# A graph kernel's second edge scatter: three more waits of GpSimd in each piece of 17 transfers

**Profile.** How to read it: one execution, slowest core, us unless ns; L and a number is a source line. 1 busy time by engine, 2 the same in 40 slices (tenths; PEclk the granted TensorE clock), 3 DMA queues, 4 the chain that set the end, 5 groups by cost and what they waited for, 6 DMA issues and landing times.

```text
span 4908.5 us, 56344 instructions
## 1 busy us (share of the span) xinstructions
PE 2935.0 (60%) x14794; PEld 1820.9 (37%) x14794; DVE 3365.4 (69%) x5316; ACT 1563.7 (32%) x5020; POOL 3403.7 (69%) x3420
## 2 busy tenths in 40 slices
PE   0030000002777777776888888888877777777768
PEld 0020000001222222223666666666654444444445
DVE  9969910003555555554999999999987777787762
ACT  0000000001333333332333333333325555555552
POOL 0777777777777777777777777777607777777760
PEclk9999999999999999998999999999989999999986
DMA  5021000002434443446111111111005555555572
GB/s 206 7 45 27 5 7 7 7 7 54 109 108 108 108 108 108 108 108 84 31 29 31 30 30 30 30 30 28 27 24 154 157 157 156 157 156 153 157 132 51
DMA packets 341989, 377.32 MB, mean 77 GB/s; under 512 B 211574, under 2 KB 261944, under 8 KB 341560
## 3 DMA queue, kind: packets, MB, share of 16 engines
q0 software_dynamic: 153760, 303.39, 24.7%
q1 hardware_dynamic: 163528, 52.18, 4.5%
q10 hardware_dynamic: 24656, 21.24, 1.3%
HBM read 322.46 MB, written 54.11 MB: 77 GB/s over the span
## 4 chain that ended last, share of the span: by engine, by line
POOL 34%; PE 27%; issue 22%; DVE 10%; DMA 5%; ACT 1%; DVEq 0%; POOLq 0%; ACTq 0%; SPq 0%
POOL sorted L401 16%; POOL acc L422 11%; POOL room L422 8%; PE ps L1139 7%; PE ps L1094 5%; PE ps L1230 4%; PE ps L1210 3%; DVE acc L740 2%; DMA room<-h_rows,rw 2%; DMA acc<-t_rows,acc 2%; PE ps L1191 1%; DVE room L596 1%; DVE room L706 1%; DVE acc L496 1%; PE ps L1264 1%
## 5 line engine op out<-in xcount | busy, mean ns | idle before, releaser
L401 POOL DMA_INDIRECT sorted<-srec,spos x1564 | 1679.4, 1074 | 608.8 <-issue 476.5
L1139 PE MATMUL ps<-room 128*128 128x512 f32 x1760 | 837.5, 621 | 1057.1 <-DVE room L596 1056.6
L422 POOL DMA_INDIRECT acc<-t_rows,acc x880 | 839.3, 954 | 416.2 <-issue 260.8
L422 POOL DMA_INDIRECT room<-h_rows,rw x880 | 832.0, 945 | 273.3 <-issue 262.4
L1139 PEld LDWEIGHTS ps<-room 128*128 128x128 f32 x1760 | 326.7, 195 | 1567.2 <-DVE room L596 1190.0
L922 ACT ACTIVATE room<-room,rw 128x160 f32<-128x160 f32 x880 | 304.6, 416 | 714.0 <-DMA room<-h_rows,rw 714.0
L626 DVE TENSOR_TENSOR room<-room,ps 128x768 f32<-128x768 f32 x220 | 210.0, 955 | 456.4 <-DMA room<-h_rows,rw 456.3
L1324 PE MATMUL ps<-ws,acc 128*128 128x448 f32 x880 | 425.0, 609 | 113.4 <-ACT acc L1060 113.4
L586 DVE MEMSET acc<- 128x25088 f32 x1 | 21.0, 20965 | 524.0 <-issue 524.0
L841 DVE TENSOR_TENSOR acc<-acc,ps 128x768 f32<-128x768 f32 x220 | 209.9, 954 | 245.5 <-issue 169.7
L1094 PE MATMUL ps<-cst,room 128*128 128x128 f32 x1862 | 302.8, 287 | 118.1 <-DVE room L706 59.7
(11 more groups left out here) (155 smaller groups left out, 5095.1 us busy)
## 6 DMA issues: line engine op xcount, KB each, us to landing
sorted<-srec,spos POOLq DMA_INDIRECT x1564
sorted<-acc ACTq DMA_DIRECT2D x1, 14080.0 KB, 51.6
room<-h_rows,rw POOLq DMA_INDIRECT x880, 2.7
acc<-sorted SPq DMA_DIRECT2D x44, 320.0 KB, 3.4
acc<-t_rows,acc POOLq DMA_INDIRECT x880, 3.0
srec<-in_rec POOLq DMA_DIRECT2D x46, 272.0 KB
t_rows<-base SPq DMA_DIRECT2D x49, 176.0 KB, 1.9
acc<-in_x SPq DMA_DIRECT2D x1, 3920.0 KB, 62.0
```

The source lines that it names most:

```text
L401: nc.gpsimd.indirect_dma_start(out=eD[l], out_offset=bass.IndirectOffsetOnAxis(ap=spos[:, h, k:k + 1], axis=0), in_=srec[:, h, k * r:(k + ...
L422: nc.gpsimd.indirect_dma_start(out=dst, out_offset=None, in_=table, in_offset=bass.IndirectOffsetOnAxis(ap=idx, axis=0)).then_inc(done, 16)
L1139: last = t.matmul(ps[:, 2 * (s % 2) + w, :], oh[:, s % 2, 2 * w + cc, :], xu[:, t5, 2 * w + cc, 3 * V:XU], start=(cc == 0), stop=(cc == 1))
```

**Starting point.**

| what | value |
|---|---|
| median of 3 runs | 4920.1 us (4885.8 to 4923.86) |
| profiled execution, its own time | 4910.19 us |
| its span | 4908.5 us |
| VectorE busy | 3365.4 us (69%) |
| GpSimd busy | 3403.7 us (69%) |
| TensorE busy (matmul) | 2935.0 us (60%) |

**Computes.**

```python
h = relu(layernorm(x))
# layer 0: rows of h gathered at dst, messages summed at src, then a node-wise product
xj0, xj1 = split(h[dst])
m0, m1 = tp(xj0, xj1, dist, r_vec, wm000, wm011, wm101, wm110)
d0, d1 = lin(xj0, xj1, lm0, lm1)
agg = segment_sum(merge(m0 + d0, m1 + d1), src, N)
u = tp(split(h), split(agg), wu000, wu011, wu101, wu110) + lin(split(h), lu0, lu1)
x = x + h + u
# layer 1: rows gathered at src, gated messages summed at dst
h = relu(layernorm(x))
messages = tp1(h[src], edge_attr_4) * sigmoid(edge_attr_16 @ W_rad.T + b_rad)
x = x + lin(h + segment_sum(messages, dst, N), L_s, L_v)
```

**Patch.** In the second scatter alone (`load` is true there), GpSimd waits ahead of transfers 4, 9 and 13 of each piece until all transfers of that buffer so far have landed, and counts a semaphore (`pool_go`) up. The first scatter is as it was.

```diff
+RESTS = (4, 9, 13)
...
                     for k in range(CH):
+                        if load and k in RESTS:
+                            pool.wait_ge(sent[l][h], 16 * k + j * (16 * CH))
+                            pool.sem_inc(pool_go, 1)
                         nc.gpsimd.indirect_dma_start(
                             out=eD[l], out_offset=bass.IndirectOffsetOnAxis(ap=spos[:, h, k:k + 1], axis=0),
                             in_=srec[:, h, k * r:(k + 1) * r], in_offset=None).then_inc(sent[l][h], 16)
```

**Effect.** New time over old: 1.0188, so slower.

| | before | changed kernel |
|---|---|---|
| median of 10 runs | 4919.2 us (4883.21 to 4925.63) | 4993.67 us (4984.05 to 5029.65) |
| profiled execution, its own time | 4910.19 us | 5030.92 us |
| its span | 4908.5 us | 5028.8 us |

The ratio of the mean times (5004.8 over 4912.4 us) is 1.0188, with a 95% interval of 1.0153 to 1.0224: slower. The medians differ by 74.5 us, a ratio of 1.0151. The profiled execution is 120 us longer than that of before; the difference between 74.5 and 120 is taken up in the last experiment.

What follows compares the result with a forecast made beforehand. The node stage (VectorE and TensorE) was taken to end last, the scatter having about 130 us to spare; 186 us of added waits would delay the gathers some 60 us: 4920 + 60 = 4980 us, predicted 4981, between 4930 and 5015 us.

Steps and rivals of the forecast that it cites:

- The path: Second scatter on GpSimd beside the node stage: about 130 us to spare, anything beyond delays layer 1's gathers in full.
- What of a wait costs: 138 added waits in the second scatter: each costs the landing of the transfer issued just before; no work is removed.
- The size of a wait: Each added wait in the second scatter: 1.35 us more, 186 us in all, between 1.11 us (153) and 1.53 us (211).
- The way to no loss: Second scatter: rests absorb most of 131 us of transfer stretching, scatter grows only 60 to 80 us, time 4920 us.
- The total: Whole kernel: 4920 + 60 = 4980 us, bounds 4945 and 5007; predicted 4981 us; slower by over 1% at chance 0.62.
- the size of the delay: Start of layer 1's gathers: some 60 us later, with the scatter ending near 3727 us.
- The row: GpSimd's existing wait at each piece's end: 80.6 us in 44 times, 1.83 us each against a 0.30 us gap.

Runs made afterwards that it cites:

- the last experiment: The changed kernel run once more, unaltered, against the kernel before: 5023.73 us against 4918.86 us, ratio 1.0229.

**Why the prediction was right in its path, short in the cost of a wait, and near in its total by luck.**

The main cause of the slowdown is this: each of the 138 new waits sits out the landing of a transfer issued just before, the scatter grows by 238 us, about 126 us of that fit into the time in which the node stage was still running, and the rest delays the load of the sorted records, and with it layer 1, by 114 us in the profiled executions (3667.99 to 3782.35 us). Between like executions the kernel is 107 us slower; the medians differ by 74.5 us. The profiled execution of the kernel before took 4910 us, where its longer executions have a median of 4920 us. Against the profiled execution with the waits kept but met (span 4923.0 us, load at 3672.27 us) the load comes 110.1 us later and the end 105.8 us, in keeping with the 107 us.

- **The path.** The prediction said that the scatter runs beside the node stage with about 130 us to spare, and that whatever goes beyond comes on the path in full. That was right. With one added wait in each piece of 17 in place of three the scatter grew by 87.5 us and the time stayed (4916.6 us, ratio 0.9984); with two it grew by 163.9 us, the records were loaded 39.5 us late, and the median was 39.5 us up; with six the load was 362.0 us late and the one time measured 361 us longer. The node stage ended at 3667 to 3672 us every time.

- **What of a wait costs.** The prediction charged the exposed landing, not the wait as an instruction. That was right too: with 135 of the 138 waits and counts kept, but for transfers that had landed before, the kernel took 4920.22 us and all 782 gaps were 0.3 us.

- **The size of a wait: the step that failed.** The prediction gave each wait 1.35 us more than the gap it replaces, 186 us in all, between bounds of 153 and 211 us. Measured were 238 us, beyond the upper bound. It took the 0.72 us between the landing and the next instruction at the end of a piece for the start of a load, and put 0.30 us in its place for an indirect transfer. But GpSimd takes as long to resume with an indirect transfer. In the changed kernel the transfer ahead of the first added wait ends at 2288.60 + 0.95 = 2289.55 us, the semaphore count behind the wait is seen at 2303.5 us, and the next transfer starts at 2304.23 us, 0.7 us later. Of the 138 waits 124 are 1.9 us long. The whole 1.83 us of a wait at the end of a piece, less the gap, would have made 211 us. Behind the first two, the added waits average 1.98 us, 0.15 us more than that, some 20 us in all, and why they are longer no run here shows; the first two add some 16 us (next point). The Trainium skill, DMA: Bandwidth & Descriptors, section "Anatomy of one DMA", puts the fixed cost of a transfer at about 2 us and most of it into the confirmation of the last write; the trace agrees with the size, with 2.1 us from issue to landing in the kernel with six waits in a piece, and does not show how it divides.

- **The first waits**, which the prediction did not price apart. Two added waits at the start took 14.68 and 5.56 us in place of some 2 us, together some 16 us of the 238. They stand where the last gathers of layer 0 are still on their way, of which the slowest took 23.1 us from issue to landing. Whether the first wait stood ahead of transfer 2, 4 or 9, the transfer behind it started between 2303.0 and 2306.0 us, so it was held by something that ends at a fixed moment; that this is the gathers fits the times, and no run tested it. The sum of the growth closes: 289.4 + 197.0 - 238.4 = 248.0 us of gaps more and 2.4 us at the ends of the pieces, less 876.2 - 864.2 = 12.0 us of shorter transfers, is 238.4 us.

- **The way to no loss**, that the added waits take up the stretching of the transfers: it was worth 131 us in the prediction (1.125 us is the average of 2360 to 3540 us; over all 782 transfers it is 1.120 us, which makes 127 us). The waits gave nothing of it. The 12.0 us of shorter transfers come from the 68 that now run behind the node stage, at 0.961 us each; beside the node stage a transfer took 1.126 us, as before (1.125 us), and with six waits in a piece 1.185 us. So the prediction was right to doubt it, and the stretching goes with the node stage: its reason was that each transfer meets the same work of VectorE as before. That it is VectorE's work and no other of that stage, no run tested by itself. The Trainium skill, SBUF — State Buffer, section "SBUF: two separate sides", says that a VectorE instruction with two operands from SBUF can lock GpSimd out of a port pair that they share, against a GpSimd instruction that reads SBUF; no run here shows whether this is at work.

- **The total.** 4981 us was forecast and 4993.67 us measured. It is as near as that by luck, because of a second thing which the prediction left out. The output stage, the last 100 us or so behind the last gather, is held by TensorE, and in some executions it ran at the upper level of the clock (granted 1.00) and in others at the lower (0.50): 83.2 against 119.1 us from the last gather's start to the end. The ten times of the changed kernel stand six at 4984 to 4995 us and four at 5026 to 5030 us; those of before two at 4883 to 4886 us and eight at 4906 to 4926 us. Level against level the change costs 5027.2 - 4920.2 = 107.0 us and 4991.0 - 4884.5 = 106.5 us. Had the levels been mixed as in the kernel before, the median would have been near 5027 us, above the range. In a repetition it was 5023.73 us. Right, then, are the direction and the reason; the size of the delay was foreseen as 60 us and was 107 to 114.

- **What stays open.** The changed kernel had the short output stage in 8 of 16 runs and the kernel before in 7 of 40. With waits that cost nothing (met ones, or one in a piece) it was 6 of 20, with two in a piece none of 4. Whether a later start of layer 1 makes it likelier, or that is chance, no run here settles. That the clock sets the two levels is read from one trace of a short execution beside those of long ones, and from the mean granted clock of each execution, 0.960 to 0.962 in short ones against 0.950 to 0.954 in long ones (and 0.873 to 0.874 against 0.864 to 0.867 where an idle stretch near the start was granted less); no experiment held it fixed.

**What to carry to other kernels.**

A wait for the transfer just issued costs its landing and the restart of the engine, here 1.64 us more than the plain gap in the steady part and 1.7 to 1.9 us on average with the long waits at the start; a wait for something that has landed cost nothing that could be measured. Work beside a longer stage is free up to the slack, which is read as the one long wait where the two strands meet, and one to one beyond it: price the number of waits against that wait. Where a row of the kernel has the very wait that a change adds, take it whole: cutting a part off by reasoning made about half of the miss here. The row gave 1.53 us a wait, the prediction took 1.35, and 1.73 was measured, so the whole row would still have been short.

**What the runs showed of the hardware that was not expected.**

GpSimd needs some 0.7 us from the moment at which a landing is seen to the start of its next transfer, whether that is a plain or an indirect one, though two indirect transfers in a row stand only 0.30 us apart. An indirect transfer of the scatter took 1.126 us on average beside the node stage and 0.961 us behind it. The same program, with the start of the last gather within 3 us, ended 36 us earlier or later, with the TensorE clock in its last stretch granted at 1.00 for the most part in one execution and at 0.50 in the other: the 32x160 product took 354 ns on average in the one and 517 ns in the other. A comparison of medians over such a kernel can be off by a third of the effect, 74.5 against 107 us here.
